# Attention and grouped 1x1 convolution in fp32: order of the second layer's fourth product and of the maximum's copy at the edge of a period

## What was changed

In projecting periods TensorE issues the fourth product (c = 3) right behind the third, ahead of `max_broadcast` and `sum_broadcast`, where it stood behind both. ScalarE takes all four GELUs and then copies the maximum, where it copied the maximum between the third and the fourth. Every wait moves with its product. The edge of period 0, which has no second layer, and the periods from 24 on are as they were.

```diff
@@ TensorE, period(), y = not first
                 if y:
-                    pe.wait_ge(xy_loaded[2], 16 * g if raw else xy_count(g - 1))
-                    layer2(2, raw, y_ps[2])
+                    for c in (2, 3):
+                        pe.wait_ge(xy_loaded[c], 16 * g if raw else xy_count(g - 1))
+                        if c == 3:
+                            pe.wait_ge(y_saved, START + CT * (g - 1) + 1)
+                        layer2(c, raw, y_ps[c])
                 if ahead:
                     max_broadcast(g + 1)
                 sum_broadcast(g)
-                if y:
-                    pe.wait_ge(xy_loaded[3], 16 * g if raw else xy_count(g - 1))
-                    pe.wait_ge(y_saved, START + CT * (g - 1) + 1)
-                    layer2(3, raw, y_ps[3])
                 if ahead:
                     values(LAST, g)
@@ ScalarE, period()
                 if y:
-                    for c in range(CT - 1):
+                    for c in range(CT):
                         if c == 1:
                             act.wait_ge(max_folded, g + 2)
                         layer2(c, g - 1, y_buf[c], y_ps[c], not project)
@@
                 max_copy(g + 1)
-                if y:
-                    layer2(CT - 1, g - 1, y_buf[CT - 1], y_ps[CT - 1], not project)
                 act.activation(warm[:, :], ones[:, :], ACT.Exp)
```

## The program it belongs to

```python
q = einsum('oc,bcn->bon', wq, xf) + bq[:, None]     # k and v in the same way
energy = einsum('bci,bcj->bij', q, k)               # contraction over the 128 channels
attn = softmax(energy, axis=-1)
out = einsum('bcj,bij->bci', v, attn)
out = einsum('oc,bcn->bon', wo, out) + bo[:, None] + xf
# second layer: four groups of 128 channels
y = gelu(out + einsum('bhwij,ijk->bhwik', out, wc), approximate=False)
```

## Baseline

| what | value |
|---|---|
| median of three runs | 2081.6 us (2081.29 to 2082.07) |
| profiled execution: its time, its span | 2082.14 us, 2080.3 us |
| busy share PE / DVE / ACT / POOL | 98% / 88% / 85% / 81% |
| granted TensorE clock, mean | 0.996 |
| chain that ended last: PE / ACT / DVE | 48% / 18% / 12% |
| one projecting period, fold of the maximum to fold of the maximum (DVE L1140, 996.87 to 1059.53) | 62.66 us |
| 512-column matmul in that period, start to start | 0.23 us |

### Its profile

The page is one execution under the profiler, slowest core; times in us unless marked ns, Lnnn a source line. Parts: engine busy times, 40 slices in busy tenths (PEclk is TensorE's granted clock), DMA queues, the critical chain, the costliest instruction groups (busy, mean ns, idle before and its releaser), DMA issues.

```text
span 2080.3 us, 31678 instructions
## 1 busy us (share of the span) xinstructions
PE 2036.2 (98%) x8896; PEld 1550.9 (75%) x8896; DVE 1831.6 (88%) x2399; ACT 1766.7 (85%) x2591; POOL 1682.9 (81%) x935
## 2 busy tenths in 40 slices
PE   8999999999999999999999999999999999999998
PEld 7877777777777777777777777777777777777774
DVE  3378999999899999999998899998999999999997
ACT  4477889888888888898888899888898899999995
POOL 3368889888879888889887789888898788888894
PEclk9999999999999999999999999999999999999999
DMA  5213443335663244442466433344444622221124
GB/s 187 102 50 112 161 136 120 113 120 172 210 198 108 83 153 152 160 131 103 136 210 214 165 116 107 119 151 164 158 156 153 197 71 71 71 71 62 45 75 142
DMA packets 136041, 271.60 MB, mean 131 GB/s; under 512 B 15280, under 2 KB 33712, under 8 KB 129584
## 3 DMA queue, kind: packets, MB, share of 16 engines
q1 hardware_dynamic: 135984, 270.86, 39.2%
HBM read 144.71 MB, written 134.48 MB: 134 GB/s over the span
## 4 chain that ended last, share of the span: by engine, by line
PE 48%; ACT 18%; DVE 12%; issue 11%; DMA 1%; POOL 1%; ACTq 1%; SPq 0%; DVEq 0%; POOLq 0%
PE s_ps L482 6%; PE s_ps L483 6%; PE s_ps L484 6%; PE pv_ps L541 5%; ACT p_ps L816 5%; PE pv_ps L484 4%; PE pv_ps L483 4%; PE pv_ps L482 4%; DVE sum_sb L1158 4%; DVE max_sb L1135 3%; ACT s_sb L790 3%; PE w_ps L484 2%; PE w_ps L482 2%; PE w_ps L483 2%; DVE even_lo L1150 2%
## 5 line engine op out<-in xcount | busy, mean ns | idle before, releaser
L1031 POOL TENSOR_TENSOR s_sb<-s_sb,max_all 128x1024 f32<-128x1024 f32 x465 | 1111.7, 2412 | 0.0
L1135 DVE TENSOR_TENSOR max_sb<-s_ps,max_sb 128x1024 f32<-128x1024 f32 x480 | 582.7, 1214 | 42.7 <-ACT s_sb L790 39.1
L790 ACT ACTIVATE s_sb<-s_ps 128x1024 f32<-128x1024 f32 x512 | 526.2, 1028 | 109.8 <-PE s_ps L484 62.9
L482 PE MATMUL s_ps<-q_hi,k_lo 128*128 128x512 f32 x1024 | 479.7, 468 | 16.2 <-DVE max_sb L1132 5.3
L1158 DVE TENSOR_TENSOR sum_sb<-p_ps,sum_sb 128x512 f32<-128x512 f32 x713 | 483.4, 678 | 0.0
L816 ACT ACTIVATE p_ps<-s_sb 128x512 f32<-128x512 f32 x744 | 423.8, 591 | 0.0
L484 PE MATMUL s_ps<-q_hi,k_hi 128*128 128x512 f32 x1024 | 403.2, 394 | 0.0
L483 PE MATMUL s_ps<-q_lo,k_hi 128*128 128x512 f32 x1024 | 402.9, 393 | 0.0
L1005 POOL TENSOR_TENSOR rsum_all<-odd_nat,rsum_all 128x512 f32<-128x512 f32 x217 | 283.2, 1305 | 136.1 <-ACT odd_nat L825 136.1
L1150 DVE TENSOR_TENSOR even_lo<-p_ps,even_hi 128x512 fp32r<-128x512 f32 x496 | 337.3, 680 | 23.7 <-ACT p_ps L816 23.7
L482 PEld LDWEIGHTS s_ps<-q_hi,k_lo 128*128 128x128 f32 x1024 | 192.9, 188 | 120.9 <-issue 40.7
(11 more groups left out here) (203 smaller groups left out, 3259.2 us busy)
## 6 DMA issues: line engine op xcount, KB each, us to landing
x_raw<-in_x_dram SPq DMA_DIRECT2D x96, 256.0 KB, 6.9
xs_hi_scratch<-xs_hi SPq DMA_DIRECT2D x24, 1024.0 KB, 4.4
xs_lo_scratch<-xs_lo SPq DMA_DIRECT2D x24, 1024.0 KB, 7.4
xs_hi<-xs_hi_scratch SPq DMA_DIRECT2D x92, 256.0 KB, 5.1
xs_lo<-xs_lo_scratch SPq DMA_DIRECT2D x92, 256.0 KB, 6.0
x_scratch<-in_x_dram SPq DMA_DIRECT2D x8, 1024.0 KB, 5.8
xs_hi<-x_scratch SPq DMA_DIRECT2D x32, 256.0 KB, 3.9
q_hi_scratch<-stage_hi SPq DMA_DIRECT2D x31, 256.0 KB, 2.9
```

What stands on the lines that cost most here:

```text
L482: pe.matmul(o, a_lo, b_hi, start=start, stop=False)
L790: act.activation(s_sb[:, p, :, :], s_ps[:, p % 2, :, :], ACT.Copy).then_inc(s_saved, 1)
L1031: pool.tensor_tensor(s_sb[:, p, :, :], s_sb[:, p, :, :], max_all[:, None, :].broadcast_to([P, 2, QC]), ALU.subtract)\
L1135: dve.tensor_tensor(max_sb[:, :, :], s_ps[:, p % 2, :, :], max_sb[:, :, :], ALU.max)\
```

## Expected

TensorE, busy 98% of the span, was taken to bound the projecting periods. 17 edges at -0.1 us plus 3 us for late loads gave +1 us: 2082.5 us, no change within 0.2%, range 2073 to 2092.

## Timing with the edit

Run time went up by 0.92%.

The changed kernel took 2101.98 us (median of four, 2098.14 to 2103.08), against 2081.84 us for the kernel before on the same chip: a ratio of 1.0092, 95% interval 1.008 to 1.0105. It is slower by about 20 us. The profiled execution took 2098.14 us, its span is 2096.3 us.

A forecast was written before the change was run, and what follows sets the result against it.

The forecast's parts named there:

- The stall: At each changed edge, scores of pair 1 wait for the reciprocal, 1.39 us later: about 0.7 us of new TensorE idle time.
- -0.1 us for each edge without a late load: Net effect booked for each of 17 edges, from a range of -0.15 to +0.1 us per edge.
- that TensorE makes up its 0.7 us in later waits: Later in the period, TensorE recovers its 0.7 us from 0.65 us and more of waits, because ScalarE delivers earlier there.
- 0.16 and 0.49 us of waits for VectorE: TensorE's two main waits for VectorE's maxima in the period read, which ScalarE's earlier delivery was to shrink.
- Its first split: VectorE's first split behind the reciprocal starts 0.8 us later; its 0.49 us wait absorbs part, its later waits the rest.
- ScalarE's lead: At the edge, the copy fills ScalarE's 1.26 us wait; next period's table load and first exponentials come some 0.55 us earlier.
- The forecast's way to 2072 us: ScalarE's 0.55 us is the chain in most periods: 23 times 0.4 us gained; faster by over 0.2% had chance 0.24.
- The late loads of x: At six edges reloading k or v, the moved product waits for x: 0.3 to 1 us each, 2 to 6 in all.

## Looking back

### Why the prediction was wrong

What was forecast: 2082.5 us, no change within 0.2%, in a range from 2073 to 2092. Measured: 2101.98 us, 0.9% slower and outside the range.

**The main cause.** The fourth product of the second layer, 1.39 us of matmuls, moved ahead of the spread of the softmax sum. VectorE's reciprocal of this sum, 3.36 us long, reads it straight from PSUM, from a bank into which TensorE writes the scores of pair 1 (the second pair of key blocks of the next period) soon after. It started 1.40 us later; these scores, which had 0.7 us in hand, waited for it at all 23 changed edges, and TensorE was 0.8 us late for the rest of each period. With the sum's spread moved alone behind the fourth product, and the maximum's copy and the GELUs left in place, the kernel took 2097.81 us against 2081.47, with the same wait; with that spread behind only half of the product, 0.71 us later in place of 1.40, it took 2084.26 us against 2081.78; and the changed kernel with the sum in another bank, where these scores need not wait, took 2085.22 us against 2081.78. Together they show the wait to be sufficient for the loss of each period, and to carry about 17 of the 20 us. In the traces, 22 periods at 0.85 us are 18.8 of the 20.1 us; the other 1.3 us lie in four disturbed periods, three of them with a late load.

**The stall was forecast, with its size nearly right.** The reciprocal was put 1.39 us later (measured 1.40) and the new idle time of TensorE at about 0.7 us an edge. Measured: the first matmul 0.75 us later, and 0.85 from the second one on, as the group that waited has 0.33 us between its first two matmuls in place of 0.23. The prediction had no term for these 0.1 us. It then took -0.1 us for each edge without a late load, although its own 0.7 us of new idle time against 0.65 us of later waits give +0.05.

**The step that failed: that TensorE makes up its 0.7 us in later waits.** The forecast counted 0.16 and 0.49 us of waits for VectorE later in the period as time to be saved, as ScalarE would deliver earlier there. The first was a wait of a weight load. The matmuls around it, in the kernel before, start 0.23 us apart, so no time of TensorE was lost there and none could be saved (start, duration):

```profile
1016.22 0.39 PE L484 MATMUL pv_ps<-even_hi,v_hi 128*128 128x512 f32 x1
...
1016.45 0.39 PE L482 MATMUL s_ps<-q_hi,k_lo 128*128 128x512 f32 x1
1016.68 0.39 PE L483 MATMUL s_ps<-q_lo,k_hi 128*128 128x512 f32 x1
```

The second was real: 0.33 us of matmul time were lost, by the starts of three matmuls of the kernel before, which are 0.45 and 0.34 us apart in place of 0.23:

```profile
1029.20 0.40 PE L484 MATMUL w_ps<-xs_hi,wT_hi 128*128 128x512 f32 x1
1029.65 0.51 PE L482 MATMUL s_ps<-q_hi,k_lo 128*128 128x512 f32 x1
1029.99 0.40 PE L483 MATMUL s_ps<-q_lo,k_hi 128*128 128x512 f32 x1
```

But it is no slack: what TensorE waits for there hangs on TensorE. The same instruction of ScalarE (the high half of an exponential) follows without a wait in the kernel before and waits for the late TensorE in the changed one, and VectorE's next maxima wait for ScalarE in turn. Later in the same period TensorE's wait is back at its old size. The first two lines are of the kernel before, the others of the kernel after:

```profile
1014.19 0.62 ACT L808 ACTIVATE odd_hi<-s_sb 128x512 fp32r<-128x512 f32 x1
...
1016.21 0.68 DVE L1150 TENSOR_TENSOR odd_lo<-p_ps,odd_hi 128x512 fp32r<-128x512 f32 x1
...
1023.10 0.64 ACT L807 ACTIVATE odd_hi<-s_sb 128x512 fp32r<-128x512 f32 x1 [0.59 <-PE pv_ps L541]
...
1024.41 0.68 DVE L1147 TENSOR_TENSOR odd_lo<-p_ps,odd_hi 128x512 fp32r<-128x512 f32 x1
...
1025.94 1.23 DVE L1132 TENSOR_TENSOR max_sb<-s_ps,max_sb 128x1024 f32<-128x1024 f32 x1 [0.26 <-ACT s_sb L789]
...
1038.77 0.19 PEld L482 LDWEIGHTS s_ps<-q_hi,k_lo 128*128 128x128 f32 x1 [0.50 <-DVE max_sb L1132]
```

TensorE was 0.85 us late behind the stall and 0.82 to 0.83 us late 24 us further on (1038.77 against 1029.65, each from its own edge at 1006.75 and 998.46): it made up 0.03 us. In these lines the ring is TensorE's product of probabilities and values, then ScalarE's exponential and copy of scores, then VectorE's maxima, then TensorE's scores; a delay of TensorE goes round with it.

VectorE did not carry the loss. Its first split was 0.82 us late (0.8 was forecast), and it made that up in its later waits, as forecast: 17.7 us behind the edge it was 0.09 us ahead of before (1024.41 against 1016.21), and only then did the late TensorE hold it up through ScalarE.

**ScalarE's lead came and bought nothing.** The table load and the exponentials of the next period were to start 0.55 us earlier; they started 0.55 and 0.46 us earlier. By pair 1 the lead was 0.16 us, since GpSimd gets the maximum 1.4 us later and ScalarE can take pair 1 only 5.6 us behind the start of that copy. With the stall taken out by the other bank and a lead of 0.12 us left at pair 1, an undisturbed period was still 0.07 to 0.15 us longer than before. The trace has TensorE 0.2 us late there ahead of the scores already, from the wait for the other bank; that this wait is the whole rest was not tested by itself. The forecast's way to 2072 us, 0.4 us gained per edge with ScalarE as the chain, did not open in that run either. Whether the full 0.46 us, kept through pair 1, would gain something is not shown, as no run kept it.

**The late loads of x.** Forecast: six edges, 2 to 6 us. Measured: three edges, 2.6 us of waits in the trace (0.47, 1.20 and 0.95). The mechanism held, but the term was sized too high at 3 us. Before, TensorE waited 0.20, 1.42 and 0.32 us for late loads of q a few us behind the same three edges, and these waits are gone in the changed kernel; on balance these three periods together grew by 1.0 us more than the 0.85 us of each other one.

**A cost that the forecast did not have, and that the changed kernel only just escapes.** With ScalarE's copy of the maximum behind the fourth GELU and TensorE's order left alone, the copy is 2.45 us late; GpSimd then finishes pair 1 late, ScalarE starts it 0.89 us late, and the kernel took 2098.72 us against 2081.47. In the changed kernel with the sum's spread put back ahead of the fourth product the wait for the reciprocal is gone, but the copy is 2.2 us late; ScalarE starts pair 1 0.61 us late, and the kernel took 2094.89 us against 2081.47. Both agree with a limit of 1.6 us (2.45 - 0.89 and 2.2 - 0.6). The 1.4 us of the changed kernel stay 0.16 us inside it. Two limits thus stand side by side at this edge, the reciprocal's (0.7 us in hand) and the copy's (1.6 us in hand), and an order that spares one by breaking the other gains little: it made good 7 of the 20 us.

The same gap at the same place of the 23 changed edges, 0.59 us before the same matmul in 22 of them, is what the Trainium skill, page "Perfetto Trace Analysis", section "Optimization Strategy", calls consistent bubbles on the engine that should be saturated, which it says can mean that SBUF or PSUM is too small for the next tile. The trace agrees: with the sum in another bank the bubble is gone and the kernel is 17 us faster. The same page, in "Identifying the Most-Contended Engine", warns that matmul busy time is not a good measure of how close TensorE is to roofline; here it was 2036.2 us before and 2037.3 after, and says nothing of the 20 us.

### What to carry to other kernels

When a product is moved ahead of a short result that a slow reader takes straight from PSUM, compare the delay with the gap between the reader's end and the next writer of that bank (here 1.40 us against 0.7): here what exceeded the gap was lost on TensorE each time, and half of that delay, which just fitted, cost a sixth. Do not book an engine's later waits as room to catch up until it is clear that the work waited for does not hang on that same engine; and take lost time from the distance of matmul starts, not from waits of weight loads. When two results leave the same edge for two engines, note the time in hand of each before changing their order.

### What was not expected of the hardware

A group of 512-column matmuls that had to wait started its second matmul 0.33 us behind the first, where an unbroken stream has 0.23 us: each of these stalls cost about 0.1 us beyond the wait. The reciprocal of 128x512 fp32 from PSUM took 3357 to 3358 ns in all 31 executions of the changed kernel, five times the 0.68 us of an addition or a copy of the same size, and the same 3358 ns from the bank of the scores and from the other one.
